# Score chunks of query tiles 1 and 2 placed around the last score chunk of tile 0, on four PSUM pairs

### Which function is being tuned?

```python
# per batch item: 4096 tokens, H = 1024, FF = 4096
xn = layernorm(x)
q, k, v = split(xn @ W_qkv.T)
attn = softmax(q @ k.T / sqrt(H))
x = x + layernorm((attn @ v) @ W_out.T)
xn2 = layernorm(x)
h = gelu(xn2 @ w1 + b1) @ w2 + b2
x = x + layernorm(h * sum(renormalised top-2 router probabilities))
```

### Which lines change?

Chunks 0 to 2 of tile 0 now use pairs 0, 1 and 3; chunk 0 of tile 1 (pair 2) comes ahead of chunk 3 of tile 0 (pair 0). Chunks 1 to 3 of tile 1 use pairs 1, 3 and 2, and the softmax tail of tile 1 and chunks 0 and 1 of tile 2 come ahead of the context of tile 0. After that context stand chunks 2 and 3 of tile 2, and from tile 3 on the order is that of before. The loads of tile 2 are put into their queues ahead of tile 0's softmax tail.

```diff
--- before.py
+++ after.py
@@ -567,26 +567,21 @@
     t_ctx, t_ub, t_uT, t_out = {}, {}, {}, {}
     t_x2, t_x2s, t_xnb, t_xns = {}, {}, {}, {}
     t_rstd = {}
-    pair_free = {}
-    out_free = [free[6], free[7]]
+    pair_free = {p: [free[2 * p], free[2 * p + 1]] for p in range(4)}
+    out_free = []
 
     def load_x(i):
         t_xf[i] = DG(xf[i % 3][:, :], xo[i * 128:(i + 1) * 128, :],
                      [t_x2s.get(i - 3), t_xnb.get(i - 3), t_qs[NQT - 1]])
 
-    def scores(i, c):
+    def scores(i, c, pr=None):
         p = i % 2
-        wide = i in (1, NQT - 1) and c == 2
-        pr = 3 if wide else c % 2
-        aft = [t_qt[i]]
+        wide = i == NQT - 1 and c == 2
+        if pr is None:
+            pr = 3 if wide else c % 2
+        aft = [t_qt[i]] + (out_free if wide else pair_free[pr])
         if i == 0:
-            aft += t_xT[8 * c:8 * c + 8]
-        if i == 0 and c < 2:
-            aft += [free[2 * pr], free[2 * pr + 1]]
-        elif wide:
-            aft += out_free
-        else:
-            aft.append(pair_free[pr])
+            aft = aft + t_xT[8 * c:8 * c + 8]
         for j in range(HC):
             for hf in range(2):
                 k = c * 1024 + hf * 512
@@ -602,9 +597,10 @@
                [tok, t_cf.get(i - 2)])
         o = pb[p][:, c * 1024:(c + 1) * 1024]
         l = lsm[:, p * 4 + c:p * 4 + c + 1]
-        pair_free[pr] = t_exp[(i, c)] = A(
+        t_exp[(i, c)] = A(
             lambda e: e.activation(o, pair[pr], AF.Exp, bias=n, accum_out=l),
             [mx, t_bmm, t_cf.get(i - 2), t_pT.get(i - 2)])
+        pair_free[pr] = [t_exp[(i, c)]]
         if wide:
             out_free[:] = [t_exp[(i, c)]]
 
@@ -645,7 +641,7 @@
                 if hf == 0 and kb == 0:
                     aft = [t_pT[i], t_ub.get(i - 1)]
                     if i == 0:
-                        aft += [free[4], free[5]]
+                        aft += pair_free[2]
                 tok = MM(bank[4 + hf], pT[p][:, kb * 128:(kb + 1) * 128],
                          xn[:, kb * H + hf * 512:kb * H + (hf + 1) * 512],
                          kb == 0, kb == NKT - 1, aft,
@@ -764,27 +760,45 @@
                                                        p=128),
                 [t_rows[n]]))
 
+
+
     load_x(0)
     load_x(1)
-    for c in range(4):
-        scores(0, c)
+    scores(0, 0, 0)
+    scores(0, 1, 1)
+    scores(0, 2, 3)
+    scores(1, 0, 2)
+    scores(0, 3, 0)
+    load_q(2)
+    load_x(2)
     softmax_tail(0)
     rescale(0)
     transpose_p(0)
-    for i in range(NQT - 3):
-        if i >= 1:
-            copy_u(i - 1)
-            transpose_u(i - 1)
-        scores(i + 1, 0)
-        scores(i + 1, 1)
+    scores(1, 1, 1)
+    scores(1, 2, 3)
+    scores(1, 3, 2)
+    out_free[:] = pair_free[3]
+    softmax_tail(1)
+    rescale(1)
+    scores(2, 0)
+    scores(2, 1)
+    context(0)
+    transpose_p(1)
+    for i in range(1, NQT - 3):
+        copy_u(i - 1)
+        transpose_u(i - 1)
+        if i > 1:
+            scores(i + 1, 0)
+            scores(i + 1, 1)
         scores(i + 1, 2)
-        if i >= 1:
-            out_proj(i - 1)
-            finish_a(i - 1)
-        scores(i + 1, 3)
+        if i == 1:
+            scores(i + 1, 3)
+        out_proj(i - 1)
+        finish_a(i - 1)
+        if i > 1:
+            scores(i + 1, 3)
         load_q(i + 2)
-        if i >= 1:
-            finish_b(i - 1)
+        finish_b(i - 1)
         load_x(i + 2)
         softmax_tail(i + 1)
         rescale(i + 1)
```

### Where does the old version spend its time?

The page is one execution under the profiler, slowest core; times in us unless marked ns, Lnnn a source line. Parts: engine busy times, 40 slices in busy tenths (PEclk is TensorE's granted clock), DMA queues, the critical chain, the costliest instruction groups (busy, mean ns, idle before and its releaser), DMA issues.

```text
span 1089.0 us, 14287 instructions; the slowest of 8 cores (1086.3 to 1089.0 us)
## 1 busy us (share of the span) xinstructions
PE 1060.9 (97%) x5226; PEld 496.4 (46%) x5304; DVE 349.9 (32%) x723; ACT 317.0 (29%) x518; POOL 101.9 (9%) x175
## 2 busy tenths in 40 slices
PE   6999999999999999999999999999999999999996
PEld 2654444444444444444444444444444444444444
DVE  0762842334433333344333322006103300330033
ACT  1474431333332233333322313203520243023300
POOL 7520000000000000000000330001000000000000
PEclk9999999999999999999999999999999999999998
DMA  9999993433344444333349999984202220220012
GB/s 124 165 185 200 157 200 66 107 81 88 75 96 88 107 107 107 90 82 73 95 88 143 149 161 201 169 173 116 79 1 78 72 45 1 67 74 15 1 47 70
DMA packets 152868, 110.05 MB, mean 101 GB/s; under 512 B 117600, under 2 KB 128096, under 8 KB 152800
## 3 DMA queue, kind: packets, MB, share of 16 engines
q0 software_dynamic: 31120, 62.94, 29.7%
q1 hardware_dynamic: 121680, 46.20, 21.0%
HBM read 88.69 MB, written 25.17 MB: 105 GB/s over the span
## 4 chain that ended last, share of the span: by engine, by line
PE 86%; DMA 7%; DVE 3%; issue 2%; POOL 1%; SPq 1%; ACT 0%; another core or an unknown queue 0%; DVEq 0%; POOLq 0%; ACTq 0%
PE pAll L116 86%; DMA xn<-xr 4%; DMA wkb<-wk 1%; DVE st L277 1%; DVE st L279 1%; DMA pT<-pb 1%; SPq L112 1%; DVE xn L294 0%; DMA xnT<-xn 0%; POOL wqb L110 0%; POOL wkb L110 0%; DVE pb L631 0%; ACT h1b L825 0%; DVE mva L281 0%
## 5 line engine op out<-in xcount | busy, mean ns | idle before, releaser
L116 PE MATMUL pAll<-xnT,qt 128*128 128x512 bf16 x1024 | 225.4, 379 | 2.1 <-DMA xnT<-xn 2.1
L116 PE MATMUL pAll<-xn,pT 128*128 128x512 bf16 x1006 | 222.3, 379 | 2.6 <-DMA pT<-pb 1.7
L116 PE MATMUL pAll<-x2T,w1b 128*128 128x512 bf16 x1002 | 221.1, 379 | 1.2
L116 PEld LDWEIGHTS pAll<-xnT,qt 128*128 128x128 bf16 x1024 | 100.0, 98 | 123.2 <-issue 3.1
L116 PEld LDWEIGHTS pAll<-xn,pT 128*128 128x128 bf16 x1024 | 100.1, 98 | 122.5 <-issue 1.9
L116 PEld LDWEIGHTS pAll<-x2T,w1b 128*128 128x128 bf16 x1024 | 99.8, 98 | 119.9 <-issue 0.6
L600 DVE TENSOR_REDUCE nmx<-pAll 128x1 f32<-128x1024 f32 x64 | 78.0, 1222 | 179.6 <-PE pAll L116 179.6
L606 ACT ACTIVATE pb<-pAll,nmx 128x1024 bf16<-128x1024 f32 x64 | 71.3, 1114 | 170.4 <-DVE nmx L600 170.4
L116 PE MATMUL pAll<-w2b,h1a 128*128 128x512 bf16 (+1 forms) x518 | 112.6, 372 | 0.7 <-issue 0.2
L116 PE MATMUL pAll<-w2b,h1b 128*128 128x512 bf16 (+1 forms) x519 | 112.4, 372 | 0.5
L958 ACT ACTIVATE x2r<-x2r,nm 128x1024 f32<-128x1024 f32 x15 | 17.2, 1148 | 214.0 <-DVE nm L956 214.0
(11 more groups left out here) (91 smaller groups left out, 605.0 us busy)
## 6 DMA issues: line engine op xcount, KB each, us to landing
xf<-xo POOLq DMA_DIRECT2D x16, 512.0 KB, 4.4
x2s<-xf POOLq DMA_DIRECT2D x16, 512.0 KB, 2.9
w1b<-w POOLq DMA_DIRECT2D x8, 1024.0 KB, 23.3
w2b<-w POOLq DMA_DIRECT2D x8, 1024.0 KB, 61.9
x2r<-x2s POOLq DMA_DIRECT2D x16, 512.0 KB, 4.8
y<-yt SPq DMA_DIRECT2D x15, 512.0 KB, 2.7
xn<-xo POOLq DMA_DIRECT2D x16, 256.0 KB, 29.1
xn<-xr POOLq DMA_DIRECT2D x16, 256.0 KB, 58.3
```

What stands on the lines that cost most here:

```text
L116: e.matmul(o, l, m, start=f, stop=s), after, sig)
```

### What were the times without the change?

| | |
|---|---|
| median of three runs | 1091.08 us |
| profiled execution, its own time | 1090.57 us |
| its span, slowest core (cores 1086.3 to 1089.0) | 1089.0 us |
| TensorE matmul busy | 1060.9 us (97%) |
| VectorE busy | 349.9 us (32%) |
| ScalarE busy | 317.0 us (29%) |
| granted TensorE clock, mean per core | 0.997 to 0.998 |

### Faster or slower?

Change in run time: -0.16%.

| | before | after |
|---|---|---|
| median of 20 runs | 1090.08 us | 1088.42 us |
| profiled execution | 1090.57 us | 1088.55 us |
| its spans by core | 1086.3 to 1089.0 us | 1085.1 to 1087.0 us |

The ratio of the times is 0.9984, 95% interval 0.9977 to 0.9990: faster by 1.7 us, where the forecast sum was 3.8 us from 1090.6. In a second comparison of the same two kernels, all on one chip, the kernel before took 1093.57 us and the changed one 1089.40: ratio 0.9960, interval 0.9947 to 0.9972, a gain of 4.2 us. Both have to be explained by one cause.

A forecast was written before the change was run, and what follows sets the result against it. TensorE was taken to bound the kernel, busy 1060.9 of 1089.0 us, so only idle time could be won: waits of 2.1 + 1.7 = 3.8 us, from 1090.6 to about 1087. Predicted 1087.0 us, range 1085.0 to 1090.0.

The forecast's parts named there:

- the forecast sum: Both TensorE waits ahead of the context of tile 0 go away: 2.1 + 1.7 = 3.8 us, from 1090.6 to about 1087.
- The second wait: TensorE's 1.7 us wait for tile 0's first transposed probabilities: five chunks, 17.4 us, run past their release, so it goes.
- The prediction's way to a slower kernel: Probability transpose slowed by loads, or reduction queue holding up the output projection: gain lost and 2 us more, 1093 us.

### Why was the prediction right in direction and range, and too high in its sum?

**The cause.** The old order made TensorE wait for DMA at two places behind the first score chunks (2.1 us for the last transposed key tiles and 1.7 us for the transposed probabilities on the core profiled), by an amount that differed from core to core; the new order puts score chunks there that are ready, and no core waits. Between the first score matmul and the context of tile 1 the changed kernel takes 58.70 or 58.71 us on each of eight cores, in two traces on different occasions. The old one took 59.20 to 62.59 us in the one and 58.71 to 60.81 us in the other. The rest of the kernel takes 892.7 to 893.3 us on every core in both orders, so all of this gain reaches the end.

**The step that was mis-sized: the sum.** The prediction took the two waits of the profiled core, 2.1 + 1.7 us, as the gain of the kernel. But the kernel's time is that of the last of eight cores, and the core shown was last because it had the longest waits. In the same execution another core ended at 1087.6 us, having lost only 0.5 us in the stretch. Each core's span less its own excess over 58.70 us gives 1085.1 to 1087.1 us, so the last core would have ended at 1087.1 instead of 1089.0: a gain of 1.9 us. The measured one is 1.7 (ratio 0.9984, 0.9977 to 0.9990). In the trace of the changed kernel the last core is indeed one that starts its scores late (135.53 us, the latest of the eight), after 11.9 us of waits for key weights. The 1.9 us could have been read beforehand from the timelines of the other cores. That the time fell inside the forecast range, 1085 to 1090 us, says little: ten of the 20 runs of the old kernel fell inside it too.

**The waits are not a constant.** In the first comparison ten runs of the old kernel took 1089.2 to 1089.8 us and nine took 1090.4 to 1092.0. In a second comparison, where the old kernel took 1093.57 us, the same change gained 4.2 us (0.9960, 0.9947 to 0.9972). Over its runs the mean span of the eight cores fell by 2.7 us (1089.5 to 1086.8), but the mean span of the last core by 4.3 (1092.0 to 1087.7): the old waits also spread the cores apart. Nor is it always the early cores that pay them: in the second trace of the old kernel a core that started its scores at 133.72 us lost 0.2 us in the stretch, and one that started at 136.62 lost 2.1, since the key tiles come at a time that differs from core to core.

**A price that the forecast did not have: the clock behind a wait.** With the swap of the two chunks undone, a core that waited 2.2 us then ran its matmuls at a granted clock of 0.50, the 1.2 GHz level, and lost 1.9 us more. With tile 2's two chunks put back behind the context, six of eight cores lost 1.6 to 2.8 us in this way behind waits of 2.9 to 4.2 us. It does not follow each wait: cores that had waited 2.9 and 3.1 us kept 1.00. The Trainium skill, in "TensorE: Matmul & The Clock Gate", Part 1, says of this clock that "the default state is throttled, and activity releases the throttle"; the windows of these runs agree: 0.50 to 0.52 granted behind the wait, and 1.00 again while the matmuls go on. For the old kernel itself this is not shown. In its two profiled executions all eight cores show 1.00 through the stretch. Its mean clocks point that way: in 24 runs of the second comparison, core records with a mean of 0.996 or less were 2.9 us longer than the others (1091.91 against 1089.06), and in 14 runs the last core was one of them. But the mean covers the whole run, and the two cores that the trace shows at the lower clock with the swap undone have means of 0.997.

**The delay that cost nothing.** Ten useless matmuls (2.16 us) ahead of the first chunk made the old kernel faster, 1092.19 us beside 1094.14 (0.9986, 0.9977 to 0.9996), and the changed kernel with the same ten took 1091.94. With the ten matmuls, six of eight cores of the old order have 0.2 us or less of waits left in the stretch. With them no core record of the old order shows a mean clock of 0.996 or less (0 of 72, against 47 of 240 without; the changed order with them has 1 of 72). A delay cannot be expected to bring the last key tiles forward, so the waits alone hardly explain a gain in time; part of what the old order lost on that chip probably stood behind the waits, at the lower clock, but no trace of it shows that. The thought that the new order hides a cost of its own falls: with the delay both orders are alike.

**The second wait, and the fear of a new one.** The prediction said that the probabilities of tile 0 would come 1.8 us before TensorE asks for them. On core 0 of the changed kernel the transpose was issued at 158.1 us and landed 6.7 us later, at 164.8, and the context started at 168.88: 4.1 us to spare. The transpose took 8.8 us on the same core before, and the forecast had carried that over. The prediction's way to a slower kernel, a late transpose or a late output projection, did not come about: TensorE waits for neither.

**Both halves are needed, with the pairs as they are now.** With the swap undone the kernel showed no gain clear of noise (0.9997, 0.9988 to 1.0006). With tile 2's two chunks put back it was slower than the old one (1.0012, 1.0003 to 1.0022): every core waited 2.9 to 4.2 us, because three chunks, 10.4 us, cover neither the softmax tail and its transpose nor the exponential of the last of them, which now stands in the pair that the context writes next. The second reason alone is worth about 2.9 us, an estimate from when that exponential ends, and the old kernel did not have it. So this run does not tell what putting the two chunks forward would be worth with other pairs.

**Left open.** Why the old kernel lost more in the second comparison than in the first was not settled: there is one profile of it from each, and neither shows the lower clock in the stretch. The four PSUM pairs were not tried by themselves, nor other pairs for chunk 3 of tile 1.

### What carries over to other kernels?

When a program runs on several cores and its time is that of the last, work out the gain for each core and take the difference of the two maxima: the waits of the slowest core alone gave 3.8 us where 1.7 was measured. A wait for a DMA is the difference of two times that both vary by core and run, so one profile does not give its size; filling it with ready work made the stretch equal on all eight cores here. Putting chunks forward to fill one wait takes them away from the next, so count both windows before moving, and look at which PSUM pair the work behind them needs.

### What was not expected of the hardware?

- The granted clock fell to 0.50 behind TensorE waits as short as 2.2 us, in the middle of dense work, and the 1.6 to 2.8 us lost beyond waits of 2.2 to 4.2 us came on top of them. Waits of 2.9 and 3.1 us on other cores passed without it.
- More work made a kernel faster: with 2.16 us of useless matmuls the old order took 1.5 to 2 us less.
- The same change gained 1.7 us in one comparison and 4.2 us in another.
